# Second attention with scores in three rotating banks, queries two steps ahead, and six tiles' first integers inside it

### What does this kernel compute?

```python
# x: (4, 256, 256); ctx_512: (4, 256, 64)
# block 3: attention, H = 16 heads, K = 128, latent 64
q_hk = (layernorm(x) @ Wq.T).reshape(b, s, H, K)
q_big = einsum('bshk,hkq->bshq', q_hk, w_kc_q)
kv_rope = kv_c * cos + rotate_half(kv_c) * sin
q_r = einsum('bshq,hqr->bhsr', q_big, W_qr)
k_r = einsum('bld,hdr->bhlr', kv_rope, W_kr)
attn = softmax(einsum('bhsr,bhlr->bhsl', q_r, k_r), axis=-1)
ctx_c = einsum('bhsl,bld->bhsd', attn, kv_rope)
ctx_lat = einsum('bhsd,hkd->bshk', ctx_c, w_kc_kv)
x = x + ctx_lat.reshape(b, s, H * K) @ Wo.T
# block 4: feed-forward, hidden 704, 8-bit inputs per row
quant = lambda v: clip(round(v * s), -128, 127) / s     # s = 127 / clip(max|v|, 1e-5) of the row
x1, x3 = split(quant(layernorm(x)) @ w13.T, 2)
gated = square(relu(x1)) * x3
x = x + quant(rmsnorm(gated, norm_w)) @ w2.T
```

### What was edited?

The scores of head n = 2g + h go to bank 0, 1 or 5 in turn (`SB`), so they wait for the exponentials three heads back, not two. All contexts use bank 4, so a context waits for the eviction of the one before. Each step holds exactly one query, that of step g+2, and ScalarE evicts it after both heads' exponentials, no longer between them. The additions of expert results (`combine`) and the LayerNorm of the next graph are placed at other steps; one `combine` and one LayerNorm statistic that stood ahead of step 0 now stand inside. The first integers of tiles 0 to 5 are made at steps 14, 16, 22, 24, 28 and 30 (`FIRST`) through bank 7, one more `q1T` slot for each tile. `ff_in` of tile 0 stands between the context of step 30 and the transposes of step 31; `ff_in` of tile 1 stands before the last output projection, no longer behind it. The feed-forward's loop is transposes back of n, `ff_in` of n+2, `ff_out` of n. Its banks per tile are (0, 1, 5) and (2, 3, 4).

```diff
-def query_order():
-    order = [(0, 0), (0, 1)]
-    for g in range(STEPS):
-        if g + 2 < AH // 2:
-            order.append((0, g + 2))
-        if g >= 2 and (g - 2) // 8 + 1 < B:
-            order.append(((g - 2) // 8 + 1, (g - 2) % 8))
-    return {q: n + 1 for n, q in enumerate(order)}
+QUERY = {divmod(n, AH // 2): n + 1 for n in range(STEPS)}
+SB = (0, 1, 5)
+FB = ((0, 1, 5), (2, 3, 4))
+FIRST = {14: 0, 16: 1, 22: 2, 24: 3, 28: 4, 30: 5}
...
 # TensorE, att_scores
-                        if g > 0 and t == 0:
-                            pe.wait_ge(ex2_ready, 4 * g + 2 * h - 1)
+                        n = 2 * g + h
+                        if n >= 3 and t == 0:
+                            pe.wait_ge(ex2_ready, 2 * (n - 3) + 2 + 1)
-                        mm = pe.matmul(bank[h][:, t * S:(t + 1) * S], ...
+                        mm = pe.matmul(bank[SB[n % 3]][:, t * S:(t + 1) * S], ...
 # TensorE, att_context
-                pe.wait_ge(cx_evac, max(g, 1))
+                pe.wait_ge(cx_evac, g + 1)
-                        mm = pe.matmul(bank[4 + g % 2][h * CD:(h + 1) * CD, 0:S], ...
+                        mm = pe.matmul(bank[4][h * CD:(h + 1) * CD, 0:S], ...
 # TensorE, the order
-            for g in range(STEPS + 2):
+            for g in range(STEPS):
                 if g >= 2:
                     att_back_transposes(g - 2)
-                if g < STEPS:
-                    att_scores(g)
-                if (0, g + 2) in QUERY:
-                    att_queries(0, g + 2)
-                if g >= 2 and ((g - 2) // 8 + 1, (g - 2) % 8) in QUERY:
-                    att_queries((g - 2) // 8 + 1, (g - 2) % 8)
-                if g % 8 == 1 and g // 8 + 1 < B:
+                att_scores(g)
+                if g + 2 < STEPS:
+                    att_queries(*divmod(g + 2, AH // 2))
+                if g % 8 == 5 and g // 8 + 1 < B:
                     att_ln_transposes(g // 8 + 1)
-                if g % 8 == 2 and g // 8 > 0 and g < STEPS:
+                if g % 8 == 2 and g >= 8:
                     att_output(g // 8 - 1)
+                if g - 1 in FIRST:
+                    ff_in_transposes(FIRST[g - 1])
                 if g >= 2:
                     att_context(g - 2)
-                if g == STEPS - 3:
-                    ff_in_transposes(0, 0, first=True)
-                if g == STEPS - 1:
-                    pe.wait_ge(f_q1T, 1)
-                    ff_in_transposes(1, 1, first=True)
+            att_back_transposes(STEPS - 2)
+            att_context(STEPS - 2)
             pe.wait_ge(wst_free, 10)
-            ff_in(0, 0)
+            ff_in(0)
+            att_back_transposes(STEPS - 1)
+            att_context(STEPS - 1)
+            ff_in(1)
             att_output(B - 1)
-            ff_in(1, 1)
-            ff_in_transposes(2, 0)
-            ff_back_transposes(0, 0)
-            ff_in(2, 0)
-            ff_in_transposes(3, 1)
             pe.wait_ge(x3_ready, B + 1)
-            ff_out(0, 0)
-            for b in range(1, B - 1):
-                for t in range(TB):
-                    ff_back_transposes(b * TB + (t - 1), 1 - t)
-                    ff_in(b * TB + (t + 1), 1 - t)
-                    ff_out(b * TB + (t - 1), 1 - t)
-                    ff_in_transposes(b * TB + (t + 2), t)
...
+            for n in range(NT):
+                ff_back_transposes(n)
+                if n + 2 < NT:
+                    ff_in(n + 2)
+                if n in (1, 2):
+                    ff_in_transposes(n + 5)
+                ff_out(n)
 # ScalarE, the order
-                if g < STEPS:
-                    att_exp(g, 0)
-                if (0, g + 2) in QUERY:
-                    att_query_evac(0, g + 2)
-                if g >= 2 and ((g - 2) // 8 + 1, (g - 2) % 8) in QUERY:
-                    att_query_evac((g - 2) // 8 + 1, (g - 2) % 8)
-                if g % 8 == 1 and g // 8 + 1 < B:
+                att_exp(g, 0)
+                att_exp(g, 1)
+                if g + 2 < STEPS:
+                    att_query_evac(*divmod(g + 2, AH // 2))
+                if g % 8 == 5 and g // 8 + 1 < B:
                     att_ln_evac(g // 8 + 1)
-                if g < STEPS:
-                    att_exp(g, 1)
...
 # VectorE, the order
             combine(0)
             layernorm_stats(0, base, l2_veps)
-            combine(1)
             att_ln_apply(0)
-            layernorm_stats(1, base, l2_veps)
...
-                if g in (2, 4):
-                    combine(g // 2 + 1)
+                if g in (0, 3, 6):
+                    combine(g // 3 + 1)
...
+                if g in FIRST:
+                    ff_first(FIRST[g], base)
+                att_inverse(g)
+                if g in FIRST:
+                    ff_first_integers(FIRST[g], base)
...
+            for g in (STEPS - 2, STEPS - 1):
+                att_back_evac(g)
+                att_context_evac(g)
+            for n in range(NT):
+                ff_gate(n, base)
+                if n >= 2:
+                    ff_result(n - 2, n // 2 - 1, n % 2)
                 ff_mean(n)
                 ff_largest(n, base)
                 ff_second(n, n % 2, base)
+                if n == 1:
+                    att_add(B - 1)
+                    dve.wait_ge(x3_ready, B + 1)
+                    layernorm_stats(B - 1, base, f_veps, keep_at=B - 1)
+                    for m in (6, 7):
+                        ff_first(m, base)
+                        ff_first_integers(m, base)
```

More of the change, by code:

```diff
@@ L986, in att_context @@
                     for h in range(2):
-                        mm = pe.matmul(bank[4 + g % 2][h * CD:(h + 1) * CD, 0:S], kvr[:, b * TB + m, 0, :],
+                        mm = pe.matmul(bank[4][h * CD:(h + 1) * CD, 0:S], kvr[:, b * TB + m, 0, :],
                                        ET2[:, g % 2, h, m, :], start=m == 0, stop=m == 1,
@@ L1018, in _, with ff_in_transposes, ff_in @@
             att_queries(0, 1)
-            def ff_in_transposes(n, g, first=False):
+            def ff_in_transposes(n):
                 pe.wait_ge(f_q1, n + 1)
-                if not first:
-                    pe.wait_ge(f_q1T, n)
-                    pe.wait_ge(f_q2T, n - 1)
+                pe.wait_ge(f_q1T, n)
+                if n < 6:
+                    pe.wait_ge(l2_T_evac, min(n // 2 + 3, B))
+                    pe.wait_ge(x3_ready, n // 2 + 2)
+                else:
+                    pe.wait_ge(f_q2T, n - 4 + 1)
                 for k in range(KT):
-                    mm = pe.transpose(bank[6][:, k * P:(k + 1) * P], tmp1[:, g, k * P:(k + 1) * P], ident[:, :])
+                    mm = pe.transpose(bank[7 if n < 6 else 6][:, k * P:(k + 1) * P], tmp1[:, n % 2, k * P:(k + 1) * P],
+                                      ident[:, :])
                 mm.then_inc(f_q1T_mm, 1)
-            def ff_in(n, g):
+            def ff_in(n):
+                bk = FB[n % 2]
                 pe.wait_ge(f_q1T, n + 1)
[L1034 to L1038, removed]
+                if n == 0:
+                    pe.wait_ge(ex2_ready, 4 * STEPS + 1)
+                elif n == 1:
+                    pe.wait_ge(et2_act, STEPS + 1)
+                    pe.wait_ge(et2_dve, STEPS + 1)
+                else:
+                    pe.wait_ge(f_g_ready, n - 2 + 1 + 1)
+                for u, lo, w, m, c in ((0, 0, 512, 0, 0), (1, 0, 512, 1, 0), (0, 512, HID - 512, 2, 0),
+                                       (1, 512, HID - 512, 2, HID - 512)):
+                    if (u, m) == (0, 2):
+                        if n == 1:
+                            pe.wait_ge(cx_evac, STEPS + 1)
+                        elif n >= 2:
+                            pe.wait_ge(f_q2T, n - 2 + 1 + 1)
                     i = 0
@@ L1041, in ff_in @@
                         for k in range(KT):
-                            mm = pe.matmul(bank[3 * g + bk][:, c:c + w], q1T[:, g, k * P:(k + 1) * P],
+                            mm = pe.matmul(bank[bk[m]][:, c:c + w], q1T[:, n, k * P:(k + 1) * P],
                                            w13p[:, part, k, u * HID + lo:u * HID + lo + w],
@@ L1063, in ff_out @@
                     for part in range(3):
-                        mm = pe.matmul(bank[7][:, 0:D], q2T[0:m, g, k * P:(k + 1) * P], w2p[0:m, part, k, :],
+                        mm = pe.matmul(bank[7][:, 0:D], q2T[0:m, n % 2, k * P:(k + 1) * P], w2p[0:m, part, k, :],
                                        start=k == 0 and part == 0, stop=k == 5 and part == 2)
                 mm.then_inc(f_o_mm, 1)
-            for g in range(STEPS + 2):
+            for g in range(STEPS):
                 if g >= 2:
@@ L1342, in ff_relu, with ff_relu_square @@
                 act.wait_ge(f_g_ready, n + 1)
-                for lo, w, bk in ((0, 512, 0), (512, HID - 512, 2)):
-                    act.activation(r1[:, lo:lo + w], bank[3 * g + bk][:, 0:w], ACT.Relu,
-                                   scale=is1[:, g:g + 1]).then_inc(f_relu, 1)
```

(77 more changed lines are left out.)

139 lines of the change are left out of this document (53 added, 86 removed).

### What did one profiled run look like?

How to read it: one execution, slowest core, us unless ns; L and a number is a source line. 1 busy time by engine, 2 the same in 40 slices (tenths; PEclk the granted TensorE clock), 3 DMA queues, 4 the chain that set the end, 5 groups by cost and what they waited for, 6 DMA issues and landing times.

```text
span 542.2 us, 9670 instructions
## 1 busy us (share of the span) xinstructions
PE 465.8 (86%) x3221; PEld 302.3 (56%) x3228; DVE 314.8 (58%) x954; ACT 271.4 (50%) x698; POOL 212.8 (39%) x369
## 2 busy tenths in 40 slices
PE   3897888888877998788987879999999987889995
PEld 2554555555433444555764546766766754556663
DVE  5887665567564564664641545546545458269863
ACT  1677766767433334223464545546536525335552
POOL 1677545555232235564410423424424334123221
PEclk9999999999898997999996999999999989999998
DMA  8996000000011923889450000000000000000000
GB/s 217 349 215 205 1 2 2 2 1 21 21 37 42 243 60 83 207 207 231 74 160 8 0 1 1 3 0 2 2 1 1 2 0 2 1 0 21 10 22 30
DMA packets 34577, 33.69 MB, mean 62 GB/s; under 512 B 5888, under 2 KB 32864, under 8 KB 34272
## 3 DMA queue, kind: packets, MB, share of 16 engines
q1 hardware_dynamic: 30224, 28.14, 18.5%
q0 software_dynamic: 3072, 4.33, 4.4%
q10 hardware_dynamic: 1232, 0.60, 0.4%
HBM read 26.44 MB, written 6.62 MB: 61 GB/s over the span
## 4 chain that ended last, share of the span: by engine, by line
PE 68%; DVE 12%; ACT 9%; issue 8%; POOL 1%; DMA 1%; ACTq 0%; DVEq 0%
PE bank L947 6%; PE bank L975 6%; PE bank L998 5%; PE bank L987 5%; PE bank L962 5%; PE bank L1042 5%; PE bank L828 4%; PE bank L642 3%; PE bank L718 3%; PE bank L1064 3%; PE bank L603 2%; PE bank L852 2%; DVE work L1512 2%; PE bank L662 2%; PE bank L766 2%
## 5 line engine op out<-in xcount | busy, mean ns | idle before, releaser
L1994 POOL TENSOR_SCALAR work<-work,R 128x256 f32<-128x256 f32 x128 | 59.0, 479 | 108.8 <-DVE R L1784 108.8
L1326 ACT ACTIVATE work<-bank,nmx 128x256 f32<-128x256 f32 x128 | 59.5, 475 | 55.3 <-DVE nmx L1772 55.3
L1932 POOL TENSOR_SCALAR work<-work,M 128x256 f32<-128x256 f32 x128 | 60.4, 488 | 38.7 <-DVE M L1512 38.6
L1772 DVE TENSOR_REDUCE nmx<-bank 128x2 f32<-128x512 f32 x64 | 41.1, 684 | 25.2 <-PE bank L975 24.9
L1512 DVE CUSTOM_DVE_ANT_0 work<-bank,Nw 128x256 f32<-128x256 f32 x128 | 46.5, 419 | 12.8 <-PE bank L610 12.4
L1145 ACT ACTIVATE bank<-bank 128x512 f32<-128x512 f32 x64 | 34.5, 584 | 23.2 <-PE bank L610 22.9
L947 PE MATMUL bank<-arena,Nw 128*128 128x256 f32 x128 | 38.7, 428 | 6.6 <-ACT work L1312 5.9
L1778 DVE COPY arena<-bank 128x256 f32<-128x256 f32 x32 | 13.6, 423 | 52.6 <-PE bank L987 52.3
L975 PE MATMUL bank<-work 64*128 64x256 f32 x256 | 42.3, 420 | 1.0 <-ACT work L1326 0.8
L642 PE MATMUL bank<-ident,work 128*128 128x128 f32 x256 | 36.8, 282 | 5.7 <-issue 5.4
L987 PE MATMUL bank<-arena,kvr 128*64 128x256 f32 x256 | 34.7, 391 | 6.0 <-DVE arena L1764 4.8
(11 more groups left out here) (215 smaller groups left out, 899.0 us busy)
## 6 DMA issues: line engine op xcount, KB each, us to landing
work<-in_wg SPq DMA_DIRECT2D x16, 176.0 KB
work<-in_wu SPq DMA_DIRECT2D x16, 176.0 KB
work<-in_wd SPq DMA_DIRECT2D x16, 176.0 KB
ysum<-eoS SPq DMA_DIRECT2D x18, 128.0 KB, 10.0
arena<-in_wq SPq DMA_DIRECT2D x1, 2048.0 KB, 10.8
arena<-in_woT SPq DMA_DIRECT2D x1, 2048.0 KB, 17.3
arena<-in_kcqT SPq DMA_DIRECT2D x1, 1536.0 KB, 20.4
Pw<-in_w13T SPq DMA_DIRECT2D x4, 352.0 KB, 6.5
```

The lines of the kernel that those rows point to most:

```text
L1326: act.activation(E2[:, g % 2, t, h, :], bank[h][:, t * S:(t + 1) * S], ACT.Exp, bias=nmx[:, g % 2, t, h:h + 1], accum_out=S2[:, g % 2, t, ...
L1932: pool.tensor_scalar(L[:, i % 4, t, :], L[:, i % 4, t, :], -1.0, M[:, i % 4, t:t + 1], ALU.mult, ALU.add).then_inc(d_ready, 1)
L1994: pool.tensor_scalar(E2[:, g % 2, t, h, :], E2[:, g % 2, t, h, :], R2[:, g % 2, t, h:h + 1], 1.0, ALU.mult, ALU.mult).then_inc(en2_ready, 1)
```

### How fast was the old version?

| | before |
|---|---|
| median of 3 runs | 554.14 us |
| runs | 554.14, 558.54, 542.95 us |
| profiled execution: time, span | 544.01 us, 542.2 us |
| PE busy | 465.8 us, 86% |
| DVE busy | 314.8 us, 58% |
| ACT busy | 271.4 us, 50% |
| POOL busy | 212.8 us, 39% |
| PE busy tenths in 40 slices | 3897888888877998788987879999999987889995 |
| chain that ended last | PE 68%, DVE 12%, ACT 9%, issue 8%, POOL 1%, DMA 1% |

### What was expected?

TensorE bounds the second attention and feed-forward except where it waits, so only idle time can go: 6 + 2.5 + 3 = 11.5 us of 554.14 gives 542.6; likeliest set a little lower at 541 us, range 529 to 554.

### Faster or slower?

Run time went down by 2.9%.

The changed kernel took 527.48 us (median of four, 525.62 to 531.43) against 551.12 us for the kernel before beside it (542.95 to 558.54): ratio 0.9707, 95% interval 0.9664 to 0.9751, or some 16 us less. The profiled execution took 525.62 us with a span of 523.8 us (before 544.01 and 542.2 us).

The account below looks back on a forecast made before the run.

Parts of the forecast that it names:

- Attention, forecast 6 us: Second attention: one query a step removes an early wait, moved queries fill some late idle time; 6 us for both.
- the 5.9 us wait in the first steps: Early attention: a step's second query waits 5.9 us in five places for ScalarE to clear bank 6; one query a step removes it.
- Third bank, forecast as small: Attention: banks 0, 1 and 5 free scores of their wait for exponentials, but ScalarE's load limits the yield; no separate size.
- ScalarE as the danger: Attention: query eviction behind four exponentials costs 0.4 us in each of 32 steps, 12.8 us, giving 561 us; slower by over 2%: 0.09.
- Seam and feed-forward, forecast 5.5 us: From the last scores to the end: 2.5 us at the seam plus 3 us in the feed-forward.
- The 2.5 us: Seam, 9 us and about half idle: tile 0's 3.5 us of matmuls now stand there, counted as 2.5 us gain.
- The gaps: Feed-forward: without first integers between gates, 0.6 us a tile and 2.15 us after the last projection mostly go, some 4 us.
- the one foreseen: Feed-forward: VectorE adds the last projection only after tile 1's second integers, and TensorE waits; 1 us back.

### Why was the prediction right, and where its sum was off?

The prediction forecast 541 us against the 554.14 us that it started from, a ratio of 0.976, with a gain of over 2% as the likeliest. Measured was a ratio of 0.9707 (0.9664 to 0.9751), some 16 us. The forecast's range of 529 to 554 us is 0.955 to 1.0 as a ratio and holds the measured one. The median of 527.48 us itself lies below 529, because the 554.14 us that it counted from were high: the kernel before also took 542.95 and 548.11 us. From the first query matmul of the second attention to the end the two profiled executions differ by 19.7 us.

The prediction's reason was that TensorE bounds the kernel, that its work stays, and that its idle time can go. For 11.6 of the 19.7 us this is what the traces show. The other 8.2 us are busy time of the same matmuls, which the prediction held to be nearly fixed. About 3.2 us of them are a lower granted clock in two places of the kernel before: a group of transposes and one of scores near the attention's end took 1.75 and 2.08 us in place of 1.09 and 1.13, and one group of output matmuls in the feed-forward 3.86 us in place of 2.24. Another 1.8 us are scores in the first steps, 15.35 us before and 13.55 us after. The rest was not followed.

**The main cause** is the even spread of the queries, one a step. Up to the last scores of the attention the whole change saves 13.7 us, and the kernel with nothing but the queries moved saves 9.1 of them; it took 0.989 of before (0.9812 to 0.9967). In the first steps two queries shared one bank, and TensorE waited 5.9 us in five places for ScalarE to clear it, after the change 0.7 us in two; in the last steps it was idle for want of a query. From the first query to the end the queries alone save 7.7 us. Two other parts cost as much when taken back out of the changed kernel: the early input matmuls (`ff_in`) of tiles 0 and 1, in front of the last projection (7.7 us more with the old order on all engines, 3.5 us of it busy time, of matmuls that ran slower behind the waits), and the first integers and statistics inside the attention (7.5 us more with them put back). These parts overlap and do not add up: the early matmuls give room for the block of VectorE work that the moved integers left behind, and without that block they alone might be worth less. That was not run.

**Attention, forecast 6 us, measured 13.7.** This is the term that was mis-sized. The prediction took the 5.9 us wait in the first steps for nearly all of it and let the queries fill only some of the idle time at the end. Corrected for the queries and the LayerNorm transposes that moved, the stretch from the first query to the first projection gave 7.1 us (5.2 of idle time), and the steps behind the third projection 7.0 (4.1 of idle time, 1.6 of clock). These last steps were short not only of queries: three LayerNorm statistics and two tiles' integers stood there, and a chain of VectorE, GpSimd's root, GpSimd's normalisation and TensorE's transposes went through them. With the queries alone moved the last steps took 22.5 us (before 23.2); with the whole change less the early statistics and integers 21.5 us; with all of it 19.4 us. The chain that ended last shows these instructions in the kernel before, and the prediction's sum did not price them.

**Third bank, forecast as small.** Right: with the scores back in two banks and all else as changed, 1.0 us more.

**ScalarE as the danger.** The other side of the prediction was a wait of 0.4 us a step for the query's eviction, which now stands behind four exponentials. It did not come: 0.7 us in two places in all, and the scores, transposes, contexts and queries follow each other without a pause from the third step to the first projection. With the queries alone moved, and evicted between the heads, the scores took up to 1.92 us a step in place of 1.13; that the place of the eviction does it was not tried alone.

**Seam and feed-forward, forecast 5.5 us, measured 6.1, by other terms.** The prediction counted 2.5 us for the 3.5 us of tile 0's matmuls, which were to fill idle time at the attention's end, 4 us for gaps in the feed-forward, and 1 us back for a wait of TensorE for VectorE's addition. That the sum comes out near the 6.1 us is luck.

The 2.5 us did not come. From the last scores to the end of the projection and both tiles' input matmuls it is 23.1 us before and after: contexts still wait for the evictions of their transposes (0.9 and 1.3 us). What the early matmuls do is to let the gates of tiles 0 and 1 run beside the projection. With the old order on all engines the whole stretch from the last scores to the first transposes back was even shorter, 23.3 us against 24.3, and the feed-forward 9.0 us longer. The value of the place is read one stage later than the prediction looked.

The gaps went, but not for the reason given. The prediction put the gap of 0.61 us a tile, and that of 2.15 us behind the last projection, to VectorE making first integers between the gates. In the kernel before both end 0.1 us behind ScalarE's clearing of a tile's input transposes out of bank 6, which the transposes back need, while VectorE's second integers were ready 1.1 us before, or earlier. With integers and input transposes put back into the feed-forward, the profile names this wait: 3.8 us at five tiles. VectorE's normalisation did take 1.60 us there and not 0.40, beside GpSimd's product, but TensorE did not wait for it. Moving the integers helped because the input transposes of four tiles moved with them. The gaps gave 2.0 us (four of 0.61 us, after the change two of 0.24) and 1.0 us (2.15 us, after the change a wait of 1.15 us for VectorE's addition, the one foreseen). The transposes that left these stages are another 1.4 us, an estimate from four groups of some 0.35 us. The last 1.6 us came from the clock: before, the last tile but one had its output matmuls at a granted clock of 0.55, 3.86 us; after, at full clock, 2.24 us.

Open: with queries and two banks as after the change, the first stretch is 2.1 us shorter than with the queries alone (48.9 and 51.0 us). Of this, 0.4 us is a set of LayerNorm transposes that stands elsewhere, and 1.6 us are the scores, 14.5 us against 16.1. The place of the expert results' additions and of the query's eviction differ between the two; neither was tried alone.

### What carries over to other kernels?

Where a bounding engine is idle in the first and the last steps and full in the middle, count its work step by step first: work that is bunched at one end and absent at the other is a gain of up to both idle times together (here 9.1 us, of some 11 us of idle time), and needed no new buffer. Read busy time with the granted clock and the length of the same groups beside it: here two fifths of the gain was busy time. Before small work of a second engine is moved into a stage, look whether that stage's bounding engine is full because of its own work or because of a chain through the second engine. Before a gap is put down to the engine with most to do, look which instruction ends just before it closes; here it was a short eviction of a shared bank on a third engine. And price an early start by what it lets other engines finish beside a long block, one stage later, not by the idle time it fills; put it back together with the orders of all the engines that lean on it.

### What did the runs show of the hardware?

A VectorE instruction that reads and writes SBUF took four times as long beside GpSimd: the 128x256 f32 normalisation took 1.60 us at the four tiles of the kernel before, and at four with the integers put back, where it started some 0.23 us after GpSimd's 1.68 us product of 128x704 had. It took 0.38 to 0.44 us where it started 0.16 to 0.24 us before that product, or away from it, and 0.40 to 0.41 us at all eight places after the change. The Trainium skill, "SBUF — State Buffer", Who interferes with whom, says that VectorE in its two-port modes contends with GpSimd for a shared pair of ports, that whoever issues first holds it for the whole instruction, and that the other blocks; the trace agrees, as the slow instruction ends 0.15 us behind GpSimd's. In which mode VectorE ran, the profile does not show.

The clock fell behind a pause. After TensorE had stood still for 8.0 us the granted clock was 0.71 over the next 5.8 us, and 24 matmuls took 4.73 us in place of 3.53; in the kernel before, behind a wait of 2.2 us in the last tiles, it was 0.55 over 3.8 us, and output matmuls took 3.86 us in place of 2.24. The Trainium skill, "TensorE: Matmul & The Clock Gate", What's actually happening, names the two levels, 1.2 GHz for an idle engine and 2.4 GHz for a busy one. The first case agrees: 0.71 is a stretch partly at the lower and partly at the upper level. So is 0.55, a stretch mostly at the lower. But in the second case the same wait of 2.2 us was followed by full clock in the changed kernel, so the pause alone did not decide it. What TensorE had done before differed: it was busy 22.0 of 24 us in front of the wait in the kernel before, and 22.8 of 23.2 us in the changed one.
